# An expert layer routed from the experts' side: gathers by expert, gates in the rows, accumulating transfers to tokens

**Trace summary.** One profiled execution on the slowest core, in us unless ns is written; L12 is line 12 of the kernel. 1 busy time (PEld: TensorE's weight loads), 2 busy tenths in 40 slices (PEclk: granted clock), 3 DMA queues, 4 the chain that ended last, 5 costly groups with the idle time before them and its releaser, 6 DMA issues. The chain is left out here.

```text
span 2359.4 us, 33910 instructions
## 1 busy us (share of the span) xinstructions
PE 1785.7 (76%) x11633; PEld 1166.6 (49%) x11633; DVE 1575.8 (67%) x2440; ACT 840.9 (36%) x1414; POOL 972.1 (41%) x782
## 2 busy tenths in 40 slices
PE   1788868986898783036545899898989888888778
PEld 1233333332333332015524777777767777777622
DVE  4667677758767645012147888888888888898432
ACT  0255534532454351010013444444444444433222
POOL 3000006400720360640266777667777776762000
PEclk8699977976997596566557999999999999999977
DMA  3403002210310000024310000000000000000000
GB/s 92 101 1 97 21 1 86 48 22 1 77 42 1 1 2 0 0 52 116 112 32 3 2 2 1 2 1 1 1 2 2 1 1 1 1 1 1 4 18 18
DMA packets 71435, 57.21 MB, mean 24 GB/s; under 512 B 38635, under 2 KB 62894, under 8 KB 68962
## 3 DMA queue, kind: packets, MB, share of 16 engines
q1 hardware_dynamic: 54114, 48.46, 7.9%
q0 software_dynamic: 17152, 6.55, 1.4%
HBM read 52.51 MB, written 31.46 MB: 36 GB/s over the span
## 5 line engine op out<-in xcount | busy, mean ns | idle before, releaser
L314 POOL DMA_INDIRECT x_slots<-xe,slot_idx x256 | 251.3, 982 | 749.9 <-issue 421.1
L510 ACT ACTIVATE probs<-psS 128x512 f32<-128x512 f32 (+3 forms) x768 | 351.7, 492 | 427.5 <-PE psS L429 276.4
L550 DVE TENSOR_REDUCE row_max<-psD 128x1 f32<-128x128 f32 (+7 forms) x512 | 369.3, 753 | 163.9 <-PE psD L349 158.1
L1023 POOL TENSOR_TENSOR feat<-feat,den 128x2048 f32<-128x2048 f32 x64 | 232.0, 3626 | 215.0 <-DVE den L1317 214.4
L348 PE MATMUL psD<-k_stack,q_stack 72*128 72x512 bf16 (+3 forms) x768 | 245.8, 379 | 92.2 <-DVE row_max L550 66.3
L999 POOL DMA_INDIRECT rows<-y_slots,idx x256 | 258.7, 1011 | 100.4 <-issue 72.0
L426 PE MATMUL psS<-q_stack,k_stack 73*128 73x512 bf16 (+3 forms) x768 | 268.9, 366 | 11.6 <-ACT probs L510 4.6
L1158 PE MATMUL psD<-v,atT 128*128 128x128 f32 x1024 | 196.7, 284 | 48.7 <-DVEq L1309 45.9
L1158 PEld LDWEIGHTS psD<-v,atT 128*128 128x128 f32 x1024 | 157.5, 198 | 69.9 <-DVEq L1309 51.6
L441 PE MATMUL psO<-probs,v_aug 128*32 128x512 f32 (+3 forms) x1536 | 189.4, 570 | 0.0
L1209 ACT ACTIVATE feat<-feat 128x2048 f32<-128x2048 f32 x64 | 122.5, 1913 | 146.8 <-DVEq L1310 146.4
(11 more groups left out here) (204 smaller groups left out, 3141.6 us busy)
## 6 DMA issues: line engine op xcount, KB each, us to landing
q_stack<-q_parts SPq DMA_DIRECT2D x48, 192.0 KB
k_stack<-k_parts SPq DMA_DIRECT2D x48, 192.0 KB
x_slots<-xe,slot_idx POOLq DMA_INDIRECT x256
rows<-y_slots,idx POOLq DMA_INDIRECT x256, 2.2
q_parts<-parts SPq DMA_DIRECT2D x4, 768.0 KB, 3.5
k_parts<-parts SPq DMA_DIRECT2D x4, 768.0 KB
wg<-in_L_ffn_w_gate SPq DMA_DIRECT2D x16, 192.0 KB, 3.6
wu<-in_L_ffn_w_up SPq DMA_DIRECT2D x16, 192.0 KB, 4.1
```

Of the source, the lines that this page charges most:

```text
L314: nc.gpsimd.indirect_dma_start(out=x_slots, out_offset=bass.IndirectOffsetOnAxis(ap=slot_idx[:, t * TOPK + r:t * TOPK + r + 1], axis=0), i ...
L510: nc.scalar.activation(probs[:, n % 2, j, 0:w], psS[:, (S_.pos - 1) % 3, 0:w], ACT.Exp, scale=SCALE).then_inc(exp_done, 1)
L550: d_done(nc.vector.reduce_max(row_max[:, i:i + 1], ps[:, 0:(qt + 1) * P], AX))
L1023: nc.gpsimd.tensor_tensor(f, f, den[:, t % 2, s].unsqueeze(2).broadcast_to([P, 2 * H1, FD]), ALU.mult).then_inc(scaled, 1)
```

**Starting point.**

| what | before |
|---|---|
| median of 3 runs | 2365.85 us |
| profiled execution | 2361.07 us, span 2359.4 us |
| busy: TensorE, VectorE, ScalarE, GpSimd | 76%, 67%, 36%, 41% |
| attention and last routing | 0 to 949 us |
| last 64 scatters, with TensorE and VectorE idle | 950 to 1035 us |
| expert stage | 1038 to 1167 us |
| linear attention, first GpSimd instruction | 1170 us |
| first row sum there (VectorE, waits 8.40 us for GpSimd) | 1203.96 us |
| 1400 to 1800 us: TensorE, VectorE, GpSimd busy | 350, 348, 279 us of 400 |
| indirect scatters: count, busy, mean | 256, 251.3 us, 982 ns |
| indirect gathers: count, busy, mean | 256, 258.7 us, 1011 ns |

**Task.**

```python
x = L0_attn_h                                         # (4, 1024, 128) f32
x = x + attention0(layernorm(x))                      # causal, 16 heads of 8
x = x + experts(layernorm(x))
x = x + linear_attention(layernorm(x))                # 16 heads of 64, softmax features, running sums
x = x + low_rank_ffn(layernorm(x))                    # 128 -> 32 -> 512, gelu, -> 32 -> 128

# experts: T = 4096 tokens, E = 64 experts, K = 8 of them per token, C = 64 slots per expert, F = 96
probs = softmax(x @ router_w.T)
topk_w, topk_ids = top_k(probs, K);  topk_w = topk_w / sum(topk_w)
onehot = flat_e[:, None] == arange(E)[None, :]        # flat_e: the 8 experts of each token, in order of tokens
pos = cumsum(onehot, axis=0)[arange(N), flat_e] - 1
valid = pos < C                                       # an expert takes its first 64 tokens
x_buf = zeros((E * C + 1, 128)).at[where(valid, flat_e * C + pos, E * C)].set(x[tok])
h = silu(xb @ w_gate) * (xb @ w_up);  y = h @ w_down  # per expert, 64 rows
contrib = y[safe] * (flat_w * valid)[:, None]
routed = segment_sum(contrib, tok, num_segments=T)
out = routed + (silu(x @ ws_gate) * (x @ ws_up)) @ ws_down
```

**Change tried.** The router's choices are turned so that each partition holds one expert and one half of a batch. Each chosen token gets a key that is larger the earlier the token is, and eight picks of the eight largest keep an expert's first 64 tokens (`first_keys`, merged over the batches and halves). The result is one table of token rows by slot and expert (`slot_row`); an empty slot points to one of 64 spare rows.

The normalised rows are stored once, with their 64 gates beside them, as `x_rows` (192 numbers per row). In the expert stage GpSimd gathers 64 of these rows per expert, VectorE multiplies the result by the gate column of the gathered rows, and GpSimd adds the 64 result rows to one of four sums in device memory (`y_sums`, zeroed by SyncE during the first batch) by an indirect transfer that accumulates. An add waits until the add before it to the same sum has ended. The linear attention loads the four sums of a tile with plain transfers by SyncE and adds them up. The hardware loops over batches, over the rounds of experts and over the tiles of the linear attention are written out.

```diff
     k_parts = nc.dram_tensor("k_parts", (SPLITS, P, S), BF16, kind="Internal").ap()
-    x_slots = nc.dram_tensor("x_slots", (SLOTS, D), F32, kind="Internal").ap()
-    y_slots = nc.dram_tensor("y_slots", (SLOTS, D), F32, kind="Internal").ap()
+    NACC = 4
+    x_rows = nc.dram_tensor("x_rows", (T + CAP, D + E), F32, kind="Internal").ap()
+    y_sums = [nc.dram_tensor(f"y_sums{a}", (T + CAP, D), F32, kind="Internal").ap() for a in range(NACC)]
...
-        slot_all = sb("slot_all", [P, TT * TOPK], I32)
-        gate_all = sb("gate_all", [P, TT * TOPK])
+        slot_row = sb("slot_row", [CAP, E], I32)
...
-                     (0, 7): ["logits"], (0, 8): ["exp"], (0, 9): ["top"], (0, 10): ["count"], (0, 11): ["slots"],
-                     (1, 0): ["gate", "gate"], (1, 1): ["gate", "gate"], (1, 2): ["gate", "gate"],
-                     (1, 3): ["gate", "gate", "index"]}
+                     (0, 7): ["logits"], (0, 8): ["exp"], (0, 9): ["top"], (0, 10): ["keys"]}
+            AFTER.update({(2, n): ["pick"] for n in range(CAP // 8)})
...
-                batch(0, True, False)
-                with eng.Fori(1, B - 1) as b:
-                    for c, per in tallies:
-                        c.enter(b - 1, per)
-                    batch(b, False, False)
-                    for c, per in tallies:
-                        c.leave(B - 2, per)
-                batch(B - 1, False, True)
+                for b in range(B):
+                    batch(b, b == 0, b == B - 1)
+            LAST = ["merge", "slot"]
             PREP = ["stats+", "root+", "norm+", "xT+", "q+", "k+", "v0+", "v1+"]
             POST = [kind for at in sorted(AFTER) for kind in AFTER[at]]
...
                         sp.wait_ge(setup_done, 1)
-                        for c in range(SLOTS // (P * NT)):
-                            sp.dma_start(x_slots[c * P * NT:(c + 1) * P * NT].rearrange("(t p) d -> p t d", p=P),
-                                         xe[:]).then_inc(zero_out, 16)
                         send_max(0, 0)
+                        sp.dma_start(x_rows[T:T + CAP], xe[0:CAP, 0, :]).then_inc(zero_out, 16)
+                        zero_sums(0)
+                    def zero_sums(a):
+                        for c in range(T // S):
+                            sp.dma_start(y_sums[a][c * S:(c + 1) * S].rearrange("(t p) d -> p t d", p=P), xe[:, :, 0:D]
+                                         ).then_inc(zero_out, 16)
+                        sp.dma_start(y_sums[a][T:T + CAP], xe[0:CAP, 0, 0:D]).then_inc(zero_out, 16)
+                    def send_rows(b):
+                        sp.wait_ge(xe_ready, b + 1)
+                        sp.dma_start(x_rows[b * S:(b + 1) * S].rearrange("(t p) d -> p t d", p=P), xe[:]).then_inc(xe_out, 16)
...
                             load_stack(b + 1, g)
 
                         send_max(b, 1)
+                        if first:
+                            zero_sums(1)
+                        else:
+                            send_rows(b - 1)
                         send_max(b, 2)
+                        if first:
+                            zero_sums(2)
+                            zero_sums(3)
+                            sp.wait_ge(zero_out, 16 * (1 + NACC * (B + 1)))
+                            sp.sem_inc(xe_free, 1)
                         if not last:
                             for g in range(NG):
...
+                        if last:
+                            send_rows(b)
+                            sp.wait_ge(keys_ready, 1)
+                            sp.dma_start(both[:, 0, CAP:2 * CAP], first_keys[E:2 * E, :]).then_inc(keys_moved, 16)
+                            sp.wait_ge(xe_out, 16 * B)
 
...
                     pool.sem_inc(setup_done, 1)
-                    pool.wait_ge(zero_out, 16 * (SLOTS // (P * NT)))
-                    pool.sem_inc(xe_free, 1)
-                    with pool.Fori(0, B) as b:
-                        pool.wait_ge(idx_ready, b + 1)
-                        pool.sem_inc(passed["pool"], 1)
-                        for t in range(NT):
-                            for r in range(TOPK):
-                                nc.gpsimd.indirect_dma_start(
-                                    out=x_slots, out_offset=bass.IndirectOffsetOnAxis(
-                                        ap=slot_idx[:, t * TOPK + r:t * TOPK + r + 1], axis=0),
-                                    in_=xe[:, t, :], in_offset=None, bounds_check=SLOTS - 1,
-                                    oob_is_err=False).then_inc(scattered, 16)
-                        pool.wait_ge(scattered, (b + 1) * (NT * TOPK * 16))
-                        pool.sem_inc(passed["pool"], 1)
-                        nc.gpsimd.memset(pool_mark[:], 0.0).then_inc(xe_free, 1)
...
-                            for t in range(NT):
-                                c = ps[:, t * E:(t + 1) * E]
-                                nc.tensor.matmul(c, before[:], chosenB[:, t, :], start=True, stop=False)
-                                last = nc.tensor.matmul(c, ones[:], seen[:, t, :], start=False, stop=True)
+                            for t in range(NT // 2):
...
-                            cnt = ps[:, 0:NT * E].rearrange("p (t e) -> p t e", e=E)
-                            dep(nc.vector.scalar_tensor_tensor(chosen[:], cnt, float(CAP), chosen[:], ALU.is_lt, ALU.mult))
-                            dep(nc.vector.tensor_tensor(slot[:], cnt, slot_base[:].unsqueeze(1).broadcast_to([P, NT, E]),
-                                                        ALU.add))
+                            nc.vector.tensor_copy(keys[:, 0, 0:CAP], first_keys[:])
+                            dep(nc.vector.scalar_tensor_tensor(keys[:, 0, CAP:CAP + HALF], rank[:], float(T - b * S), ps[:, 0:HALF],
+                                                               ALU.add, ALU.mult))
                             dve.sem_inc(d_free, 1)
-                            dep(nc.vector.tensor_tensor(slot[:], slot[:], chosen[:], ALU.mult))
-                        elif kind == "slots":
-                            dep(nc.vector.tensor_tensor(gates[:], gates[:], chosen[:], ALU.mult))
-                            dep_alone(nc.vector.tensor_copy(seen[:, 0, :], seen[:, NT, :]))
-                            for t in range(NT):
-                                last = nc.vector.max(top_slot[:, t, :], slot[:, t, :])
-                            dep(last)
-                            gates_found[0] = 0
-                        elif kind == "gate":
-                            r = gates_found[0]
-                            gates_found[0] += 1
-                            gate_b = gate_all[:, bass.ds(b * NT * TOPK, NT * TOPK)].rearrange("p (t r) -> p t r", r=TOPK)
-                            dep(nc.vector.tensor_tensor(same[:], slot[:], over(top_slot[:, :, r]), ALU.is_equal))
-                            dep(nc.vector.tensor_tensor(same[:], same[:], gates[:], ALU.mult))
-                            dep(nc.vector.reduce_sum(gate_b[:, :, r], same[:], AX))
-                        elif kind == "index":
-                            dep(nc.vector.tensor_scalar(none_slot[:], top_slot[:], 0.0, float(2 * SLOTS + 1),
-                                                        ALU.is_equal, ALU.mult))
-                            dep(nc.vector.scalar_tensor_tensor(slot_idx[:].rearrange("p (t r) -> p t r", r=TOPK), top_slot[:],
-                                                               -1.0, none_slot[:], ALU.add, ALU.add))
-                            nc.vector.tensor_copy(slot_all[:, bass.ds(b * NT * TOPK, NT * TOPK)], slot_idx[:]
-                                                  ).then_inc(idx_ready, 1)
+                        elif kind == "pick":
+                            r = picked[0]
+                            picked[0] += 1
+                            eight = first_keys[:, r * 8:(r + 1) * 8]
+                            dep(nc.vector.max(eight, keys[:, r % 2, :]))
+                            if picked[0] < CAP // 8:
+                                dep(nc.vector.match_replace(keys[:, (r + 1) % 2, :], eight, keys[:, r % 2, :], 0.0))
+                        elif kind == "merge":
+                            dve.sem_inc(keys_ready, 1)
+                            dep(nc.vector.tensor_copy(both[:, 0, 0:CAP], first_keys[0:E, :]))
+                            dve.wait_ge(keys_moved, 16)
+                            for r in range(CAP // 8):
+                                eight = slot_key[:, r * 8:(r + 1) * 8]
+                                dep(nc.vector.max(eight, both[:, r % 2, :]))
+                                if r + 1 < CAP // 8:
+                                    dep(nc.vector.match_replace(both[:, (r + 1) % 2, :], eight, both[:, r % 2, :], 0.0))
+                            dve.sem_inc(pe_input, 1)
+                        elif kind == "slot":
+                            ps = d_get()
```

(139 more changed lines are left out.)

59 lines of the change are left out of this document (33 added, 26 removed).

**Estimate beforehand.** The prediction took the kernel as a row of stages with different limits and summed stage by stage: 2366 - 84 + 90 - 28 - 10 - 12 = 2322 us, between 2280 and 2360.

**After the run.** The kernel now needs 2.1% more time.

The changed kernel takes 2415.11 us (median of 4 runs, 2413.47 to 2425.12) beside 2365.81 us for the kernel before: a ratio of 1.0208, 95% interval 1.0173 to 1.0244, so 49 us slower. The profiled execution took 2415.07 us with a span of 2412.6 us, 53.2 us more than the span before. The mean granted clock of TensorE was 0.847 in it and 0.851 before, nearly the same.

The account below looks back on a forecast made before the run.

Parts of the forecast that it names:

- the expert stage, forecast at +90: Expert stage: GpSimd issues 128 indirect transfers, 32 between rounds, so a round takes about 56 us, not 29; 90 us added.
- the linear attention, forecast at -38: Linear attention: 28 us saved by faster VectorE clamps and 10 us by a start that no longer waits for gathers.
- The removed tail: After the attention: GpSimd's last 64 scatters go, new routing of about 28 us ends near 951 us; saves about 84 us.
- written-out loops and lighter routing: Attention: unrolled loops and 10 us less VectorE routing work per batch, much of it hidden, save perhaps 12 us.
- the lower estimate of 1.0 us: Expert stage: if 64 rows are cheaper to issue than 128, at 1.0 us, the added cost is about 68 us.
- a shorter clamp: Linear attention: without GpSimd's gate multiplication VectorE's clamp falls from 2.31 to 1.21 us; about 28 us over 30 tiles.
- its quicker start: Linear attention: its start no longer waits for gathers, saving 10 us.
- The strongest way to slower: Expert stage: accumulating transfers hold GpSimd up 5 us or more per group of four, 80 us over 16; slower 0.09.

**Why the prediction was wrong.**

The forecast was 2322 us, faster; the kernel took 2415 us, slower. By the stages of the profiled executions the miss is 97 us (44 us faster forecast, 53 us slower measured): 55 us in the expert stage, forecast at +90 and measured at +145, and 50 us in the linear attention, forecast at -38 and measured at +12; the attention with its tail and the feed-forward stage together came out 8 us better than forecast. The main cause of the loss is GpSimd's instruction stream in the expert stage: that stage grew from 132.2 to 277.3 us, 145.0 us, because 64 accumulating transfers are issued in line with the 64 gathers, and 48 of them stand ahead of gathers that TensorE waits for. Without the adds it takes 163.0 us (ratio 0.9685 to the kernel before), so 114 of the 145 us go with them; the other 31 stay with the gathers and whatever else is new in the stage, which wasn't taken apart. Merely issuing the gathers of a round ahead of its adds gives back 51.6 us of the stage, which is the size of the whole loss (the kernel then took 2366.38 us, ratio 0.9980, interval 0.9945 to 1.0014).

**The removed tail was right.** It was forecast that the 64 scatters behind the attention go and that the new routing ends by about 951 us: 84 us. It ended at 936.7 us. The expert stage starts 101.1 us earlier: from VectorE's addition of the last attention output to the stage's first load it is 42.8 us where it was 134.6 (91.9 us less), and the attention ahead of it is 9.2 us shorter, where written-out loops and lighter routing were forecast at about 12. Of the 9.2 us little can be said: the same attention stage varied by 5.6 us between two executions of the old code and by 13.6 us between six of the new. The 15 picks over 576 keys took 12.3 us.

**The expert stage had the right mechanism and too small a price.** The forecast took 90 us, from 32 issues between rounds at the 1.27 us of a plain scatter, 15 us of landing and computation, and 16 issues at the end; that sum gives about 101, the same with an issue of 1.0 us was put at 68, and 90 was taken. Measured were 16 issues of 1.71 us and 16 of 1.27, then 16.8 us, thus a round of 64.7 us instead of 56; then 27 us of adds at the end and 12.5 us of idling where 3.6 passed before, a wait that the forecast did not have. The term that was mis-sized is the issue of an accumulating transfer: with plain writes of the same rows in its place one is issued every 1.21 us, a round takes 56.6 us, close to the 56 forecast, and the stage 32.9 us less. Half the rows did not make an issue cheaper, as the lower estimate of 1.0 us had it: 64 rows gathered take 0.96 us plus 0.30, and 128 rows scattered took 0.97 plus 0.30. The choice of 90, below the 101 of the sum, leaned on that. The plain-write stage, 112.2 us above the kernel before, is then close to the sum.

The Trainium skill, page "DMA: Bandwidth & Descriptors", section "SWDGE vs HWDGE vs iDMA", says that a transfer that accumulates per element can be issued from GpSimd alone. No run here issues one from elsewhere. In the changed kernel GpSimd is the engine that also issues the gathers, and it paused for no more than 0.31 us anywhere between the first add of a round and its last gather.

**Linear attention: the sign was wrong.** The forecast took VectorE to set the pace of a tile (the work on 128 tokens) and counted a shorter clamp, VectorE's limiting of the features beside GpSimd's multiplication by the gates, as about 1 us for each of 30 tiles, 28 us. The clamp did fall, from 2.31 to 1.22 us. The step that failed is that VectorE's time is the tile's time. With GpSimd made to hold its scaling of the features until VectorE had taken the summed rows, VectorE's addition of those rows was 3.3 us shorter but the tile only 1.2 us: it was 30.08 us with the short clamp, and 30.0 before with the long one. Instead VectorE waited 1.3 us more per tile for TensorE than in the kernel before. TensorE is busy for 26 to 27 us of a tile; that the hand-overs between it, VectorE and ScalarE are most of the rest is argued from the waits, and no run shortens the clamp alone. A VectorE that looked full, with 87% busy, had enough slack for the gain to vanish.

**And the loss there was not foreseen.** The forecast looked at what GpSimd's departing work had collided with, and not at what it had kept away. The gathers held GpSimd's 3.62 us scaling of the features back until VectorE was past its addition of the rows. Without them the scaling starts 0.1 us after the reciprocal that it waits for, and the addition, with both inputs in SBUF, takes 3.56 us in place of 0.29. A tile grew by 1.2 us. Over the 27 tiles from the fifth row addition to the last, the ends of the old loops included, the mean went from 30.30 to 31.30 us, 27.2 us in all; filling the pipeline ahead of them took 6.8 us less, and from the first row addition on the stage is 20.4 us longer; its quicker start gives 8.0 us back (10 were forecast), which leaves +12.4. Two runs show the cause from both sides: with the scaling held until the rows are taken, the addition took 0.29 us and the stage 32.2 us less; with only the gathers taken off GpSimd in the kernel before, the addition took 3.4 us and the stage 33.8 us more, so neither the written-out loops nor the new sums are needed for it.

The page "SBUF — State Buffer" of the Trainium skill, section "Who interferes with whom", says that a VectorE instruction with two SBUF inputs contends with a GpSimd instruction that reads SBUF, that the ports they share are an exclusive lock, and that on trn2 `tensor_reduce` never contends. The traces agree: the addition starts 0.2 us behind the scaling and ends 0.15 us behind it (1647.78 and 1647.63), while a reduction of the features in the kernel before that began 0.6 us behind the scaling and stood beside it throughout (1244.14 and 1243.53) took 2.29 us, as the others do.

**The strongest way to slower was the wrong one.** It was that an accumulating transfer reads and writes back its rows and waits for the add before it, at 5 us or more per group of four. In the changed kernel GpSimd is never idle for more than 0.31 us between issues of a round, so no such wait was felt; what hurt is that the issues themselves are long and stand in the gathers' way. The two orders of GpSimd's work together decide the sign: with both altered the kernel took 2334.54 us, a ratio of 0.9811 (0.9741 to 0.9880).

**What to carry to other kernels.**

Price an indirect transfer by its issue on GpSimd, accumulating ones separately, and read GpSimd's program as one queue: what the next round waits for goes ahead of what nobody waits for yet. Work taken off an engine also changes when its other work starts, so look at what that will then run beside, above all large GpSimd operations beside VectorE's SBUF-only ones. Before a saving on a busy engine is counted, look for the round trip between engines that takes about as long: an engine at 87% may have all the slack that the saving needs to vanish.

**What was not expected of the hardware.**

An indirect transfer of 64 rows of 512 bytes costs GpSimd 1.41 us of issue when it accumulates and 0.91 us when it writes. Its cost hardly depends on the rows: 128 rows took 0.97 us.

Between the last add and the next stage lie 12.5 us, though transfers were seen only until 1204 us of 1214. With plain writes in place of the adds the gap was 12.2 us, so the accumulation does not make it; without any indirect write to the sums 5.9 us passed after VectorE's last result. In the kernel before, 3.6 us passed after the last plain store. What fills these us stays open.
